# The first layer's normalisation and projection moved into the opening of the adjacency stage, one DMA queue in a new order, and the first feature products moved among the attention terms

## What was changed

- The clearing of the table, the load of the nodes `x` and the key rows all go through the queue of SP, in this order: edges, `x`, two of the eight clearing transfers, the keys, a third, the first four key rows, the other five. The attributes and the empty records come behind. Before, ScalarE's queue carried the clearing and then `x`. GpSimd instead of VectorE sets the zeros that are sent.
- The normalisation and projection of the first layer (`first_nodes`, and the new loops on TensorE and ScalarE) stand at the start of the adjacency block; the calls of `normalise` and `project` behind it are gone, with the 28 records that GpSimd scattered within them. These now go with the rest in the convolutions.
- VectorE handles the first two groups of node blocks before it copies the turned keys, and the other three behind it.
- In `gat_terms` the features of blocks 0 and 1 are made before the last spreading of terms and those of block 2 before the centring product; the banks of the terms are shifted by one to make room.

Left out of the diff: the new tiles and semaphores, the order of a few memsets on VectorE, the number of records scattered in the two blocks that are no longer called, and the bank of one copy.

```diff
@@ -407,14 +418,30 @@
         def _(sync):
             sync.dma_start(src_i[:], src).then_inc(edges_in, 16)
             sync.dma_start(dst_i[:], dst).then_inc(edges_in, 16)
-            sync.dma_start(at[:], attr.rearrange("p (t c) -> p t c", c=2)).then_inc(attr_in, 16)
+            full = (NB - 1) * P
+            sync.dma_start(x[:, 0:NB - 1, :], rows_of(x_in[0:full, :])).then_inc(nodes_loaded, 16)
+            sync.wait_ge(x_padded, 1)
+            sync.dma_start(x[0:N - full, NB - 1, :], x_in[full:N, :]).then_inc(nodes_loaded, 16)
+            sync.wait_ge(zeros_set, 1)
+
+            def clear(q):
+                sync.dma_start(table.rearrange("(q p w) -> q p w", q=ZD, p=P)[q], zeros[:, 0:ZW]).then_inc(table_zero, 16)
+            for q in range(2):
+                clear(q)
             sync.wait_ge(keys_copied, 1)
             sync.dma_start(key_rows.rearrange("(c t) p -> t c p", c=4), key_t[:]).then_inc(keys_out, 16)
+            clear(2)
             sync.wait_ge(keys_out, 16)
+            for u in range(SLOTS):
+                sync.dma_start(rows[:, u, :], key_rows[u * GT:(u + 1) * GT, :]
+                               .rearrange("(a t) p -> a (t p)", a=1).to_broadcast([P, GT * P])).then_inc(row_in[u], 16)
+            for q in range(3, ZD):
+                clear(q)
+            sync.dma_start(at[:], attr.rearrange("p (t c) -> p t c", c=2)).then_inc(attr_in, 16)
             sync.wait_ge(empty_set, 2)
             for k in range(4):
                 sync.dma_start(records.dram.rearrange("(p j) c -> p (j c)", p=P)[:, k * TILES:(k + 1) * TILES], empty[:]).then_inc(empty_out, 16)
-            with sync.Fori(0, CELL_TURNS) as i:
+            with sync.Fori(1, CELL_TURNS) as i:
                 for u in range(SLOTS):
 
                     sync.wait_ge(row_free, i * SLOTS + u + 1)
...
@@ -427,6 +454,7 @@
 
         @block.gpsimd
         def _(pool):
+            pool.memset(zeros[:].bitcast(F32), 0.0).then_inc(zeros_set, 1)
             pool.memset(ident[:], 0.0).then_inc(ident_set, 1)
             pool.wait_ge(ident_set, 1)
             pool.affine_select(out=ident[:], in_=ident[:], compare_op=ALU.not_equal, fill=1.0, base=0,
...
@@ -478,6 +506,24 @@
             pe.sem_inc(hot_used, 2)
             pe.wait_ge(numbers_set, 6)
             pe.matmul(ps_deg[:, 0:NB], nothing[:, 0:P], nothing[:, 0:NB], start=True, stop=False, skip_group_check=True)
+            pe.wait_ge(w1_loaded, 16)
+            for n in range(NB + 2):
+                if n < NB:
+                    pe.wait_ge(h_done, n + 1)
+                    if n >= 2:
+                        pe.wait_ge(turn_copied, n - 1)
+                    for k in range(2):
+                        last = pe.transpose(node_t[n % 2][:, k * P:(k + 1) * P], room[:, n, k * P:(k + 1) * P], ident[:])
+                    last.then_inc(turn_ready, 1)
+                if n >= 2:
+                    b = n - 2
+                    pe.wait_ge(turn_copied, b + 1)
+                    if b >= 2:
+                        pe.wait_ge(made_taken, b - 1)
+                    for k in range(2):
+                        last = pe.matmul(node_o[b % 2], turned[:, b % UN, k * P:(k + 1) * P], w1[:, k, :], start=(k == 0), stop=(k == 1),
+                                         skip_group_check=True)
+                    last.then_inc(made, 1)
 
             def rank_sums():
                 pe.wait_ge(held_ready, 1)
...
@@ -555,17 +601,40 @@
 
         @block.scalar
         def _(act):
-            act.wait_ge(zeros_set, 1)
-            for q in range(ZD):
-                act.dma_start(table.rearrange("(q p w) -> q p w", q=ZD, p=P)[q], zeros[:, 0:ZW]).then_inc(table_zero, 16)
-            full = (NB - 1) * P
-            act.dma_start(x[:, 0:NB - 1, :], rows_of(x_in[0:full, :])).then_inc(nodes_loaded, 16)
-            act.wait_ge(x_padded, 1)
-            act.dma_start(x[0:N - full, NB - 1, :], x_in[full:N, :]).then_inc(nodes_loaded, 16)
-            act.dma_start(w1[:], w1_in.rearrange("(k p) n -> p k n", p=P)).then_inc(nodes_loaded, 16)
+            act.dma_start(w1[:], w1_in.rearrange("(k p) n -> p k n", p=P)).then_inc(w1_loaded, 16)
+            act.wait_ge(eps_set, 1)
+
+            def turn_out(b):
+                act.wait_ge(turn_ready, b + 1)
+                if b >= UN:
+                    act.wait_ge(made, b - UN + 1)
+                act.copy(turned[:, b % UN, :], node_t[b % 2]).then_inc(turn_copied, 1)
+
+            def take(b):
+                act.wait_ge(made, b + 1)
+                act.copy(room2[:, b, :], node_o[b % 2]).then_inc(made_taken, 1)
+
+            def deviation(g):
+                act.wait_ge(mv_ready, (g + 1) * BG)
+                act.activation(sd[:, g * BG:(g + 1) * BG], mv[:, g * BG:(g + 1) * BG, 1], ACT.Sqrt, bias=eps[:, 0:1]).then_inc(sd_ready, 1)
+            deviation(0)
+            for g in range(NG):
+                if g + 1 < NG:
+                    deviation(g + 1)
+                act.wait_ge(shift_ready, g + 1)
+                for b in range(g * BG, (g + 1) * BG):
+                    act.activation(room[:, b, :], x[:, b, :], ACT.Relu, bias=shift[:, b:b + 1], scale=rstd[:, b:b + 1]).then_inc(h_done, 1)
+                    if b >= 2:
+                        turn_out(b - 2)
+                    if b >= 4:
+                        take(b - 4)
+            for b in range(NB - 2, NB):
+                turn_out(b)
+            for b in range(NB - 4, NB):
+                take(b)
             act.sem_inc(values_ready, SLOTS)
             act.wait_ge(numbers_set, 6)
-            act.wait_ge(places_set, 3)
+            act.wait_ge(places_set, 4)
             def weigh(v, m, t):
 
                 act.wait_ge(spot_ready, m)
...
@@ -619,25 +688,43 @@
             dve.scalar_tensor_tensor(out=key[:], in0=src_i[:], scalar=float(NP), in1=dst_i[:], op0=ALU.mult,
                                      op1=ALU.add).then_inc(keys_ready, 1)
             dve.wait_ge(keys_ready, 1)
-            dve.wait_ge(consts_set, 5)
-            dve.tensor_tensor(spare[:], slot_i[:], key[:], ALU.subtract).then_inc(keys_ready, 1)
-            dve.tensor_copy(number[:], number_i[:]).then_inc(numbers_set, 1)
-            dve.memset(one[:], 1.0).then_inc(numbers_set, 1)
-            dve.memset(nothing[:], 0.0).then_inc(numbers_set, 1)
-            dve.tensor_copy(number16[:], number_i[:]).then_inc(numbers_set, 1)
-            dve.tensor_copy(tile16[:], tile_i[:]).then_inc(numbers_set, 1)
-            dve.memset(every[:], 1.0).then_inc(numbers_set, 1)
             dve.tensor_scalar(p_i[:], dst_i[:], P - 1, None, ALU.bitwise_and).then_inc(places_set, 1)
             dve.wait_ge(places_set, 1)
             dve.tensor_scalar(minus_p[:], p_i[:], -1.0, None, ALU.mult).then_inc(places_set, 1)
             dve.wait_ge(places_set, 2)
             dve.tensor_tensor(node_b[:], dst_i[:], minus_p[:], ALU.add).then_inc(places_set, 1)
             dve.wait_ge(places_set, 3)
-            dve.wait_ge(numbers_set, 6)
             dve.tensor_scalar(node_b[:], node_b[:], 1.0 / P, None, ALU.mult).then_inc(places_set, 1)
             dve.wait_ge(places_set, 4)
+            dve.memset(one[:], 1.0).then_inc(numbers_set, 1)
+            dve.memset(nothing[:], 0.0).then_inc(numbers_set, 1)
+            dve.memset(every[:], 1.0).then_inc(numbers_set, 1)
+            def first_nodes(lo, hi):
+                dve.wait_ge(nodes_loaded, 32)
+                for g in range(lo, hi):
+                    if g < NG:
+                        for b in range(g * BG, (g + 1) * BG):
+                            dve.bn_stats(stats[:, b, :], x[:, b, :]).then_inc(stats_ready, 1)
+                        dve.wait_ge(stats_ready, (g + 1) * BG)
+                        for b in range(g * BG, (g + 1) * BG):
+                            dve.bn_aggr(mv[:, b, :], stats[:, b, :]).then_inc(mv_ready, 1)
+                    if g >= 1:
+                        at = slice((g - 1) * BG, g * BG)
+                        dve.wait_ge(sd_ready, g)
+                        dve.reciprocal(rstd[:, at], sd[:, at]).then_inc(rstd_ready, 1)
+                        dve.wait_ge(rstd_ready, g)
+                        dve.scalar_tensor_tensor(shift[:, at], mv[:, at, 0], -1.0, rstd[:, at], ALU.mult, ALU.mult).then_inc(shift_ready, 1)
+            first_nodes(0, 2)
             dve.wait_ge(keys_turned, 1)
             dve.tensor_copy(key_t[:], ps_t[0:TC, :, :]).then_inc(keys_copied, 1)
+            dve.wait_ge(consts_set, 5)
+            dve.tensor_tensor(spare[:], slot_i[:], key[:], ALU.subtract).then_inc(keys_ready, 1)
+            dve.tensor_copy(number[:], number_i[:]).then_inc(numbers_set, 1)
+            dve.tensor_copy(number16[:], number_i[:]).then_inc(numbers_set, 1)
+            dve.tensor_copy(tile16[:], tile_i[:]).then_inc(numbers_set, 1)
+            dve.wait_ge(numbers_set, 6)
+
+            first_nodes(2, NG + 1)
             dve.wait_ge(keys_ready, 2)
             dve.wait_ge(pair_set, 2)
```

(59 more changed lines are left out.)

## What the kernel has to compute

```python
edge_index = jnp.stack([src, dst])
h = jnp.maximum(_layernorm(x, axis=-1), 0.0)
x = x + _L0_gnn_ref(h, L0_gnn_W1, L0_gnn_b1, L0_gnn_W2, L0_gnn_b2, edge_index)
h = jnp.maximum(_layernorm(x, axis=-1), 0.0)
x = x + _L1_gnn_ref(h, edge_index, edge_attr_2, L1_gnn_W_forward, L1_gnn_W_reverse, L1_gnn_attn_forward)
h = jnp.maximum(_layernorm(x, axis=-1), 0.0)
x = x + _L2_gnn_ref(h, src, dst, L2_gnn_W0, L2_gnn_al0, L2_gnn_ar0, L2_gnn_W1, ...)   # three attention layers
h = jnp.maximum(_layernorm(x, axis=-1), 0.0)
x = x + _L3_gnn_ref(h, edge_index, L3_gnn_W, L3_gnn_att_src, L3_gnn_att_dst, L3_gnn_bias)
return x

def gcn_conv(x, W, b, src, dst, num_nodes):      # the convolution of L0, used twice, W1 is 256 x 128
    h = x @ W
    ...
    return segment_sum(h[s] * (dinv[s] * dinv[d])[:, None], d) + b

def _gat_layer(h, W, al, ar, src, dst, residual):  # L2; L3 is alike
    feat = (h @ W).reshape(N, H, D)
    el = jnp.sum(feat * al[None], axis=-1)
    er = jnp.sum(feat * ar[None], axis=-1)
    e = jax.nn.leaky_relu(el[src] + er[dst], 0.2)
    ...
```

## The kernel as it stood

| What | Before |
|---|---|
| median of 3 runs | 4063.41 us |
| profiled execution: its own time, span | 4062.65 us, 4060.5 us |
| busy share PE, PEld, DVE, ACT, POOL | 71%, 60%, 83%, 67%, 33% |
| POOL indirect adds to the table (L450) | 392 of 1588 ns on average, 622.7 us busy |
| POOL record scatters (L139) | 287 of 986 ns on average, 282.9 us busy |
| first table add, last record scatter | start at 83.42 us, start at 1240.79 us |
| mean granted TensorE clock | 0.863 of full speed |

### Profiler output for the unedited kernel

The page is one execution under the profiler, slowest core; times in us unless marked ns, Lnnn a source line. Parts: engine busy times, 40 slices in busy tenths (PEclk is TensorE's granted clock), DMA queues, the critical chain, the costliest instruction groups (busy, mean ns, idle before and its releaser), DMA issues. The chain is left out here.

```text
span 4060.5 us, 76166 instructions
## 1 busy us (share of the span) xinstructions
PE 2871.3 (71%) x28039; PEld 2437.5 (60%) x28039; DVE 3355.4 (83%) x5926; ACT 2714.2 (67%) x5607; POOL 1328.7 (33%) x1111
## 2 busy tenths in 40 slices
PE   1215454446981566664699996999969999769997
PEld 0113232324651343432699985999949999569997
DVE  4997777746643788877999998999979999799998
ACT  1226666652122554552799986999959999689997
POOL 1777888877776777760000000000000000000000
PEclk9997666668995666776899998999989999889999
DMA  8222222226831222231021210121111212102122
GB/s 303 33 28 29 38 29 36 19 9 163 200 92 48 54 54 53 54 43 40 8 80 49 64 54 25 49 82 50 52 41 49 67 53 64 45 14 77 49 64 65
DMA packets 328345, 246.45 MB, mean 61 GB/s; under 512 B 83504, under 2 KB 316210, under 8 KB 326962
## 3 DMA queue, kind: packets, MB, share of 16 engines
q1 hardware_dynamic: 244476, 188.23, 15.8%
q0 software_dynamic: 78944, 29.73, 7.6%
q10 hardware_dynamic: 4566, 23.91, 1.5%
HBM read 213.46 MB, written 28.32 MB: 60 GB/s over the span
## 5 line engine op out<-in xcount | busy, mean ns | idle before, releaser
L450 POOL DMA_INDIRECT table<-adj_value,adj_cell x392 | 622.7, 1588 | 226.3 <-issue 146.0
L750 DVE TENSOR_SCALAR_CACHE_REDUCE adj_same<-adj_rows,adj_key 128x1792 bf16<-128x1792 f32 (+1 forms) x392 | 457.8, 1209 | 145.1 <-PE adj_ps_c L523 81.7
L523 PE MATMUL adj_ps_c<-adj_pair,adj_same 128*128 128x2 bf16 x2940 | 130.5, 165 | 492.3 <-DVE adj_same L750 179.4
L1163 POOL DMA_INDIRECT l_row<-node_rows,l_rec x416 | 420.0, 1010 | 134.2 <-issue 126.5
L1708 PE MATMUL g3a_ps<-g_parts,g3a_pos 128*128 128x195 bf16 x2500 | 429.2, 248 | 40.0 <-DVE g3a_side L1814 38.8
L1708 PE MATMUL g0a_ps<-g_parts,g0a_pos 128*128 128x195 bf16 x2500 | 428.5, 248 | 37.9 <-DVE g0a_side L1814 36.4
L1708 PE MATMUL g1a_ps<-g_parts,g1a_pos 128*128 128x195 bf16 x2500 | 429.0, 248 | 34.6 <-DVE g1a_side L1814 33.2
L1708 PE MATMUL g2a_ps<-g_parts,g2a_pos 128*128 128x195 bf16 x2500 | 428.3, 248 | 35.4 <-DVE g2a_side L1814 33.9
L523 PEld LDWEIGHTS adj_ps_c<-adj_pair,adj_same 128*128 128x128 bf16 x2940 | 125.3, 103 | 545.9 <-issue 520.2
L1176 PE MATMUL l_ps<-l_value,l_hot 128*128 128x260 f32 x832 | 333.4, 560 | 156.4 <-DVE l_acc L1344 90.3
L1710 PE MATMUL g3a_ps<-g_parts,g3a_side 128*128 128x195 bf16 x2500 | 429.0, 248 | 0.0
(11 more groups left out here) (431 smaller groups left out, 7141.7 us busy)
## 6 DMA issues: line engine op xcount, KB each, us to landing
gcn_cols<-table SPq DMA_DIRECT2D x24, 1600.0 KB
g_cols<-table SPq DMA_DIRECT2D x32, 1024.0 KB, 5.4
adj_rows<-key_rows SPq DMA_DIRECT2D x28, 896.0 KB, 4.5
table<-zeros ACTq DMA_DIRECT2D x8, 2512.5 KB, 27.0
g_cols<-table SPq DMA_DIRECT2D x16, 1152.0 KB, 5.9
g_cols<-table SPq DMA_DIRECT2D x24, 768.0 KB, 4.7
g_er<-er_rows SPq DMA_DIRECT2D x64, 256.0 KB, 3.5
g_cols<-table SPq DMA_DIRECT2D x12, 864.0 KB, 5.1
```

Source lines behind the costliest of these rows:

```text
L450: pool.indirect_dma_start(out=table.rearrange("(w o) -> w o", o=1), out_offset=bass.IndirectOffsetOnAxis(cell[:, u, k:k + 1], 0), in_=valu ...
L523: last = pe.matmul(ps[u][:, 2 * k:2 * k + 2], same[:, r * GT + k, :], equal, start=(j == 0 and k == 0), stop=False, skip_group_check=True)
L750: dve.tensor_scalar(same[:, r * GT + j:(r + 1) * GT, :].rearrange("p k q -> p (k q)"), rows[:, u, j * P:GT * P], key[:, bass.ds(n * GT + j ...
L1163: pool.indirect_dma_start(out=row[:, u, k, :], out_offset=None, in_=node_rows, in_offset=bass.IndirectOffsetOnAxis(rec[:, j, 0:1].bitcast( ...
```

## A guess before measuring

The prediction took GpSimd's stream of indirect transfers as the bound from first table add to edge layer. Its gains, 5.2 + 7.5 + 9, about 22 us, gave 4041 us, with 4032 to 4052 us in 8 of 10 cases.

## Timing with the edit

Change in run time: -1.0%.

The changed kernel took 4021.62 us (median of 4 runs, 4018.64 to 4024.93), the kernel before beside it 4062.71 us: a ratio of 0.9899, 95% interval 0.9885 to 0.9913, some 41 us less. The prediction said 4041 us, 4032 to 4052. The direction was right, the size about half of what came.

The account below looks back on a forecast made before the run.

Parts of the forecast that it names:

- the two halves: Attention layers: some 9 us over four layers; before the edge layer: 5.2 us from block ends and 7.5 us from an earlier start.
- the removed work lay beside the path: Before the edge layer: normalisation and projection, some 40 us on VectorE, ScalarE and TensorE, lie beside GpSimd's stream.
- the earlier start: Opening: first table add near 76 us instead of 83.42 us, behind some 28.1 MB at 397 GB/s; 7.5 us gained.
- the attention layers: Three of five feature blocks fill TensorE's waits of 1.06 and 1.29 us; first product about 2.3 us earlier, some 9 us over four layers.
- the waits of the convolutions' block: GpSimd's stream: the same 392 adds and 287 scatters remain; no gain was forecast beyond the removed blocks' end waits.
- only by the two waits at their ends: GpSimd's stream at the two removed blocks: waits of 3.02 and 2.81 us become the usual 0.30; about 5.2 us gained.

## Review

### Why the prediction was right in direction and wrong in size

**The main cause.** The gain of 41 us has two halves. With the new order of the feature products alone the kernel took 4041.7 us against 4061.8 us, 20 us less: TensorE no longer waits before these products, and its granted clock stays at 1.00 through the first of them where it had fallen to 0.50. With the opening alone it took 4038.3 us, 23.5 us less: GpSimd's stream of adds and scatters starts 8.0 us earlier, has two block ends of about 3 us fewer in it, and ends with a wait of 2.6 us at the end of the convolutions instead of 9.2. The prediction gave the two halves 9 and 12.7 us.

**Right: the removed work lay beside the path.** The prediction read that GpSimd's stream of indirect transfers sets the time up to the edge layer, and that the normalisation and projection, some 40 us on the other engines, lay beside it. So it was: VectorE's idle time before the edge layer grew from 40.87 to 72.80 us, and the last record scatter started 12.5 us earlier, not 40.

**Right: the earlier start.** The first table add was forecast at 76 us by the bytes ahead of the last clearing transfer and came at 75.38 us, 8.0 us earlier against 7.5. The clearing was what it waited for: the first group's values, which are made behind its cells, were copied at 55.23 us. In the run with the opening alone it was 78.13 us, and yet the last add came at 891.34 us against 891.74 us in the changed kernel. From first to last add it took 818.5 us before (817.6 to 819.7 in three traces with the old opening) and 816.4 us after (813.2 to 816.4 in four with the new one). What shortens this part is not shown.

**Wrong: the attention layers, 9 us forecast, some 18 to 20 measured.** The prediction let three blocks of products fill TensorE's two waits of 1.06 and 1.29 us and counted these waits as the gain, 2.35 us a layer. The step that failed is that it left the pace of the products behind the waits unchanged. In the kernel before, after these two waits, TensorE ran the features of the second layer at a granted clock of 0.50, its lower level of 1.2 GHz, with 15 records of products in 6 us; after the change the clock stayed at 1.00, its upper level of 2.4 GHz, with 24 in 5 us. And only the first layer was read, with 8.5 us from the last copy of terms to the first product. There the clock was back at 1.00 from 1928 us; the second and fourth took 10.0 and 9.8 us. All four take 4.7 us after the change, 17.9 us less in all.

What shows the clock's part is the run that moved nothing and only put more products into the waits: it did more work and took 8.4 us less (3 to 11 by the interval). The clock stayed up in three layers, which fell to 6.8 us; in the fourth, which has another wait of 1.50 us ahead, it fell to 0.50 and 9.6 us remained. So of the 17.9 us in the traces 6.5 us (1.7, 3.2 and 1.6 in three layers) are clock. From 6.8 us with the waits filled by idle work to 4.7 us with them filled by useful work it is 2.1 us a layer, 8.4 us in all: the term that was forecast at 9 us, and rightly sized. The last 3.0 us, the fourth layer from 9.8 to 6.8 us, are clock too by an estimate that gives it the 6.8 us of the others; no run kept the clock up there without moving work.

The Trainium skill, in "TensorE: Matmul & The Clock Gate", Part 1, says that the array runs at half its rate by default and that activity releases it. The trace agrees on the two levels, 0.50 and 1.00. By that page the features' pace of the kernel before would have been read as a clock level and not as their cost.

**Wrong: the waits of the convolutions' block, put at no change.** The prediction held that taking the two blocks away shortens the stream "only by the two waits at their ends", 5.2 us. Those ends are gone, and with two blocks put back into the changed kernel they cost 2.55 and 2.71 us again. But the 28 scatters of those blocks now stand in the convolutions' block, 247 instead of 219, and its own waits changed. Before, GpSimd waited 7.81 us before the 114th scatter and 9.24 us behind the last; after, 6.86 us before the 114th, 2.95 us before the 227th, which is new, and 2.58 us behind the last. That is 17.1 and 12.4 us, 4.7 us won that no term of the forecast held. So the last scatter's 12.5 us, near the 12.7 forecast, are partly luck: the new wait took 2.65 us more than the usual 0.30 from the 5.2, and the adds, 2.1 us shorter, gave most of it back. The 6.7 us behind the last scatter came on top.

The long wait is back at 9.25 us with the two blocks, and at 9.26 us when 28 records are scattered at the end of the adjacency block instead, with no block added. It stands in every trace whose convolution block has 219 scatters and in none with 247. The two runs took 4026.1 us and, on another chip, 4025.6 us against 4021.6 us of the changed kernel; their ratios to the kernel before, 0.9916 and 0.9917 against 0.9899, have overlapping intervals. What these waits are made of stays open: the trace shows no transfer of note behind the last scatter. Between the last wait in the middle and the block's end 106 scatters ran where the end took 9.2 us, and 21 where it took 2.6 us; whether that sets its length is not shown.

**What remains.** The spans of the two profiled executions differ by 43.9 us: 19.2 us up to the edge layer, 17.9 us in the four attention beginnings, and 6.8 us spread over the rest. Of that, 3.9 us lie between the edge layer's start and the first attention terms, 652.6 us before and 648.7 us after. Seven kernels that are the same there took 648.7 to 656.0 us, so no cause in the change is claimed for it.

### What to carry to other kernels

A wait of a microsecond on TensorE is not priced by its length: look at the granted clock of the work behind it, and where it is 0.50, moving work into the wait pays twice, as the products' pace nearly doubles too (15 records in 6 us, 24 in 5 us). The work has to come before the clock falls: in the fourth layer of the run with idle work it came too late and gained nothing. Read every repetition of a stage, not only the first: here four layers of one code took 8.4 to 10.0 us before and 4.7 us after. And where one engine's stream sets the time, price a change by what that stream no longer does and by the waits in it and at its ends, not by the work taken off the others.

### What the runs showed of the hardware that was not expected

- Filling two waits of 1.06 and 1.29 us with products that nobody reads made the kernel 8.4 us faster. In three of four layers the granted clock of the work behind them was then 1.00 and not 0.50; in the fourth it was 0.50 and nothing was gained.
- GpSimd's wait at a block's end behind its last indirect scatter was 2.6 us or 9.2 us, steadily by kernel: 2.57 and 2.58 us in two with 247 scatters in the block, 9.24 to 9.26 us in five with 219. Within the same block it waited 6.58 to 7.90 us before the 114th scatter in all seven, and 2.95 and 2.96 us before the 227th in the two that have one.
